# One slot per operation beside the feed-forward, z in place, the high band two slices ahead, and 1/den spread by DMA

**Trace summary.** One profiled execution on the slowest core, in us unless ns is written; L12 is line 12 of the kernel. 1 busy time (PEld: TensorE's weight loads), 2 busy tenths in 40 slices (PEclk: granted clock), 3 DMA queues, 4 the chain that ended last, 5 costly groups with the idle time before them and its releaser, 6 DMA issues.

```text
span 1286.9 us, 19447 instructions
## 1 busy us (share of the span) xinstructions
PE 1238.5 (96%) x6000; PEld 637.3 (50%) x6000; DVE 981.1 (76%) x1921; ACT 688.6 (54%) x1427; POOL 365.6 (28%) x794
## 2 busy tenths in 40 slices
PE   8998899989999999989999999999999999999998
PEld 6876444445444444445444444444444444444443
DVE  7988799959999599975998479946997499935231
ACT  6854653467445763467544663466445663466332
POOL 0025314144132431243241431233132424043101
PEclk9999899999999999999999999999999999999999
DMA  7694610017000320015000220013000400010000
GB/s 244 209 218 93 194 37 33 2 58 222 16 33 24 128 78 25 9 40 175 18 33 9 102 88 26 9 50 131 16 33 24 155 17 33 0 64 2 25 9 33
DMA packets 47269, 87.36 MB, mean 68 GB/s; under 512 B 8400, under 2 KB 24016, under 8 KB 46304
## 3 DMA queue, kind: packets, MB, share of 16 engines
q1 hardware_dynamic: 45472, 81.81, 19.7%
q0 software_dynamic: 1728, 4.72, 2.1%
HBM read 66.04 MB, written 25.19 MB: 71 GB/s over the span
## 4 chain that ended last, share of the span: by engine, by line
PE 38%; issue 20%; DVE 14%; ACT 8%; POOL 8%; DVEq 0%; POOLq 0%; ACTq 0%
PE ps_up L575 6%; PE ps_up L576 6%; PE ps_gate L575 6%; PE ps_gate L576 6%; PE ps_down L593 5%; PE ps_down L594 5%; DVE low L1187 3%; DVE hid L1542 3%; POOL rs L1118 3%; DVE h_f L1555 2%; DVE s_chan L1187 2%; ACT junk L1030 1%; ACT junk_r L845 1%; PE ps_y L559 1%; POOL rs L1115 1%
## 5 line engine op out<-in xcount | busy, mean ns | idle before, releaser
L575 PE MATMUL ps_gate<-x_hi,w 128*128 128x512 f16 x768 | 292.1, 380 | 3.1 <-DVE x_lo L1350 2.4
L575 PE MATMUL ps_up<-x_hi,w 128*128 128x512 f16 x768 | 291.4, 379 | 0.8 <-DVE h_f L1555 0.5
L576 PE MATMUL ps_gate<-x_lo,w 128*128 128x512 f16 x768 | 292.1, 380 | 0.0
L593 PE MATMUL ps_down<-w,hid 128*128 128x512 f16 x768 | 291.9, 380 | 0.0
L594 PE MATMUL ps_down<-w,hid 128*128 128x512 f16 x768 | 291.7, 380 | 0.0
L576 PE MATMUL ps_up<-x_lo,w 128*128 128x512 f16 x768 | 291.3, 379 | 0.0
L1555 DVE SCALAR_TENSOR_TENSOR h_f<-ps_up,h_f 128x512 f32<-128x512 f32 x192 | 130.8, 684 | 148.0 <-ACT h_f L1048 90.0
L1048 ACT ACTIVATE h_f<-ps_gate 128x512 f32<-128x512 f32 x192 | 111.7, 586 | 90.3 <-PE ps_gate L576 90.2
L1040 ACT ACTIVATE hid<-h_f 128x512 f16<-128x512 f32 x192 | 119.8, 624 | 72.2 <-DVE h_f L1555 71.7
L1542 DVE TENSOR_TENSOR hid<-h_f,hid 128x512 f16<-128x512 f32 x192 | 143.5, 748 | 3.3 <-ACT hid L1040 1.5
L575 PEld LDWEIGHTS ps_up<-x_hi,w 128*128 128x128 f16 x768 | 75.3, 98 | 93.6 <-DVE h_f L1555 3.4
(11 more groups left out here) (249 smaller groups left out, 1891.6 us busy)
## 6 DMA issues: line engine op xcount, KB each, us to landing
xt<-x_tok SPq DMA_DIRECT2D x64, 256.0 KB, 2.7
out<-z SPq DMA_DIRECT2D x64, 256.0 KB, 2.0
xa<-x_chan SPq DMA_DIRECT2D x28, 515.0 KB, 5.5
xb<-x_chan SPq DMA_DIRECT2D x7, 2060.0 KB, 8.3
w<-weights POOLq DMA_DIRECT2D x12, 384.0 KB, 11.8
q_in<-q_scratch SPq DMA_DIRECT2D x7, 518.0 KB, 8.2
h_in<-h_scratch SPq DMA_DIRECT2D x7, 518.0 KB, 9.2
h_scratch<-h SPq DMA_DIRECT2D x7, 512.0 KB, 10.9
```

What stands on the lines that cost most here:

```text
L575: pe.matmul(ps_gu[k % 2][g][:, :], w, x1_hi[:, b, c, :], start=(c == 0), stop=False)
L576: mm = pe.matmul(ps_gu[k % 2][g][:, :], w, x1_lo[:, b, c, :], start=False, stop=(c == NC - 1))
L593: pe.matmul(ps_d[t % 2][:, :], h_hi[:, k, t * P:(t + 1) * P], w, start=(k == 0), stop=False)
```

**Old kernel.**

| | before |
|---|---|
| time, median of 3 runs | 1291.25 us |
| time of the profiled execution | 1288.71 us |
| span of the profiled execution | 1286.9 us |
| TensorE busy | 1238.5 us (96%) |
| VectorE busy | 981.1 us (76%) |
| ScalarE busy | 688.6 us (54%) |
| GpSimd busy | 365.6 us (28%) |
| granted TensorE clock, mean | 0.994 of full |

**Task.**

```python
low = x
for _ in range(2):
    l = dwconv(low, h_filter)[:, ::2]
    h = dwconv(low, g_filter)[:, ::2]
    highs.append(h); low = l
q = k = elu(low) + 1                       # 16 heads of 32 channels
kv = einsum('bnhd,bnhe->bhde', k, low)
z = k.sum(axis=1)
num = einsum('bnhd,bhde->bnhe', q, kv)
den = einsum('bnhd,bhd->bnh', q, z)[..., None] + 1e-6
low = num / den
for h in reversed(highs):
    low = dwconv(repeat(low, 2), h_synth) + dwconv(repeat(h, 2), g_synth)
a = layer_norm(x + low, norm_gamma, norm_beta)
x1 = layernorm(x + a)
out = layernorm(x1 + (silu(x1 @ wg.T) * (x1 @ wu.T)) @ wd.T)
```

**Change tried.** Four things are changed together. The table is rewritten with one entry for each single operation of an engine group (`norm2` splits into `centre` and `norm2`, `synth2` into `synth2_high` and `synth2_low`, the tap chains into their taps), and the closing layer norm's steps (`z_mean`, `square`, `z_scale`, `normalise`, `store`) become entries too. The output z is written over x1 instead of into a tile of its own. The load of xb and the high-band taps work two slices ahead. The denominator is computed on 32 partitions for each chunk of 128 channels (eight copies of each of four heads), and DMA copies 1/den to the 128 partitions of `att`, where a matmul with `spread` and a ScalarE copy did so. The loops over slices are unrolled further, since the first slice and the last two differ.

```diff
+AFTER, FIRST = "iteration behind the next", "next iteration, in the first alone"
 BESIDE = {
-    (0, 4): [(LATE, "kv", 0), (LATE, "blocks", 0), (NOW, "norm3", 4), (NOW, "xbeta", 7), (NEXT, "high1", 0)],
-    (0, 5): [(NOW, "norm3", 5), (NOW, "norm1", 6), (NOW, "norm1q", 6)],
...
+    (0, 9): [(NEXT, "dens", 0), (NEXT, "dens_add", 0), (NOW, "norm1", 7), (NOW, "normq", 6),
+             (NEXT, "synth1a", (0, 0))],
+    (0, 10): [(NOW, "normx", 6), (NEXT, "synth2_high", 0), (NOW, "norm1q", 7), (NOW, "centre", 7)],
+    (0, 11): [(NEXT, "attend", 0), (NEXT, "synth2", 1), (NOW, "norm2", 7)],
+    (0, 12): [(NEXT, "attend_kv", 0), (NEXT, "synth2_low", 0), (NEXT, "synth1a", (0, 1))],
+    (0, 12.5): [(NOW, "norm3", 6), (NOW, "store", (0, 0)), (NOW, "z_mean", (0, 0)), (NEXT, "synth1b", (0, 0))],
...
+    (1, 8): [(AFTER, "high1_taps", (0, 1)), (ANA, "band2_taps", (0, 0))],
...
-        z_heads = sb("z_heads", [P, NC, HEADS])
-        spread = sb("spread", [HEADS, NC, P])
-        den = sb("den", [HEADS, QW])
+        z_heads = sb("z_heads", [P, NC, HEAD])
+        den = sb("den", [P, QW])
-        att = sb("att", [P, 2, QW])
+        att = sb("att", [P, NC, QW])
-        z = sb("z", [P, DSUB, C])
...
         def iterations(eng, body):
-            with eng.Fori(0, 2) as i:
-                body(i, 0, True, False)
+            body(0, 0, True, False)
+            body(1, 0, True, False)
             body(2, 0, True, True)
             body(3, 0, False, True)
-            with eng.Fori(PER_BATCH, ITERS - 1) as i:
+            with eng.Fori(PER_BATCH, ITERS - 2) as i:
                 body(i, 1, False, False)
+            body(ITERS - 2, 1, False, False)
             body(ITERS - 1, 1, False, True)
...
+            def dens(j, batch, _):
+                hold(sp, den_step, 2 * (j + 1))
+                for c in ((2, 3, 0, 1) if first(j) else range(NC)):
+                    rows = den[c * HEAD:(c + 1) * HEAD, :]
+                    sp.dma_start(att[:, c, :],
+                                 rows[:, None, :].to_broadcast([HEAD, CHUNK_HEADS, QW])).then_inc(ld_att[c], 16)
...
                 for c in range(NC):
-                    mm = pe.matmul(ps_y[0:HEADS, 0:QW], z_heads[:, c, :], q_in[:, c, :], start=(c == 0),
-                                   stop=(c == NC - 1))
+                    mm = pe.matmul(ps_y[c * HEAD:(c + 1) * HEAD, 0:QW], z_heads[:, c, :], q_in[:, c, :],
+                                   start=True, stop=True)
                 mm.then_inc(den_ready, 1)
             def attend(j, batch, c):
                 if c == 0:
-                    pe.wait_ge(den_step, 2 * (j + 1))
-                    pe.wait_ge(x1_lo_ready, SUBS * j)
                     pe.wait_ge(s_out, SUBS * j)
                 else:
                     pe.wait_ge(att_done, NC * j + c)
-                pe.matmul(ps_y[:, 0:QW], spread[:, c, :], den[:, :], start=True, stop=True)
                 pe.matmul(ps_x[:, 0:QW], kv_blocks[:, c, :], q_in[:, c, :], start=True, stop=True
                           ).then_inc(qk_ready, 1)
...
-            def attend(j, batch, c):
-                act.wait_ge(qk_ready, NC * j + c + 1)
-                act.wait_ge(syn2_step, N_SYN2 * (NC * j + c - 1))
-                nc.scalar.activation(att[:, c % 2, :], ps_y[:, 0:QW], ACT.Copy).then_inc(rden_out, 1)
...
             def attend(j, batch, c):
-                dve.wait_ge(rden_out, NC * j + c + 1)
-                V.tensor_tensor(att[:, c % 2, :], ps_x[:, 0:QW], att[:, c % 2, :], ALU.mult).then_inc(att_done, 1)
+                dve.wait_ge(qk_ready, NC * j + c + 1)
+                dve.wait_ge(ld_att[c], 16 * (j + 1))
+                V.tensor_tensor(att[:, c, :], ps_x[:, 0:QW], att[:, c, :], ALU.mult).then_inc(att_done, 1)
...
-                        V.scalar_tensor_tensor(out=z[:, t, :], in0=ps_d[t % 2][:, :],
+                        V.scalar_tensor_tensor(out=x1[:, b * DSUB + t, :], in0=ps_d[t % 2][:, :],
```

More of the change, by code:

```diff
@@ L83 @@
[L83 to L99, removed]
@@ new lines @@
+    (0, 13): [(ANA, "band2", 0), (NEXT, "synth1a", (1, 0)), (NEXT, "attend_kv", 1)],
+    (0, 13.5): [(NEXT, "attend", 1), (NOW, "normq", 7)],
+    (0, 14): [(NEXT, "synth2_high", 1), (NEXT, "synth2_low", 1), (NEXT, "xbeta", 2), (NOW, "square", (0, 0))],
+    (0, 14.5): [(NEXT, "synth1a", (1, 1)), (NOW, "z_scale", (0, 0)), (AFTER, "xb", 0)],
+    (0, 15): [(NEXT, "synth1b", (0, 1)), (NOW, "store", (0, 1)), (NOW, "normx", 7), (NOW, "norm3", 7),
+              (ANA, "band2", 1)],
+    (0, 15.5): [(NEXT, "synth1a", (2, 0)), (NOW, "square", (0, 1)), (NEXT, "synth1a", (2, 1))],
@@ new lines @@
+    (0, 16): [(NOW, "square", (0, 2)), (NOW, "normalise", (0, 0)), (NEXT, "synth1b", (1, 0))],
+    (1, 0): [(NEXT, "synth1b", (1, 1)), (NEXT, "synth2", 2), (NEXT, "attend_kv", 2), (NOW, "z_mean", (0, 1)),
+             (NOW, "z_scale", (0, 1))],
+    (1, 1): [(NEXT, "synth1a", (3, 0)), (NEXT, "synth1a", (3, 1)), (NOW, "z_mean", (0, 2)), (NEXT, "attend", 2),
+             (NEXT, "synth2", 3), (NOW, "normalise", (0, 1))],
+    (1, 2): [(NEXT, "synth2_high", 2)],
+    (1, 3): [(NEXT, "synth2_low", 2), (NOW, "square", (0, 3)), (NOW, "z_scale", (0, 2))],
@@ new lines @@
+    (1, 4): [(NOW, "z_mean", (0, 3)), (NEXT, "synth2_high", 3), (NOW, "normalise", (0, 2)),
+             (NOW, "normalise", (0, 3)), (NEXT, "synth1b", (2, 0))],
+    (1, 5): [(AFTER, "high1", 0), (NEXT, "synth1b", (2, 1)), (NEXT, "attend", 3)],
+    (1, 6): [(NEXT, "synth2_low", 3), (NEXT, "attend_kv", 3), (NOW, "store", (0, 2))],
+    (1, 7): [(NEXT, "synth1b", (3, 0)), (NOW, "store", (0, 3)), (NOW, "z_scale", (0, 3)), (NEXT, "synth1b", (3, 1))],
+    (1, 8): [(AFTER, "high1_taps", (0, 1)), (ANA, "band2_taps", (0, 0))],
@@ new lines @@
+    (1, 13): [(NEXT, "norm1q", 3), (NEXT, "norm3", 0), (NEXT, "normq", 1), (NOW, "z_mean", (1, 0)),
+              (AFTER, "high1_taps", (0, 2))],
+    (1, 13.5): [(NEXT, "norm2", 2), (NEXT, "norm2", 3), (NEXT, "normx", 1), (NOW, "square", (1, 0)),
+                (ANA, "band2_taps", (2, 0)), (NOW, "store", (1, 0))],
+    (1, 14): [(NEXT, "normq", 2), (ANA, "band2_taps", (2, 1)), (NEXT, "norm3", 1), (NEXT, "normq", 3),
+              (AFTER, "high1", 1)],
+    (1, 14.5): [(ANA, "band2_taps", (3, 0)), (NOW, "z_scale", (1, 0))],
@@ L136, with mixer_ffn @@
 RING = 4
-HEADS = C // HEAD
-def mixer_ffn(nc, x_tok, x_chan, taps, gamma, beta, edge, weights, identity, block_mask, head_mask, head_spread,
-              out):
+CHUNK_HEADS = P // HEAD
+COPIES = HEAD // CHUNK_HEADS
+def mixer_ffn(nc, x_tok, x_chan, taps, gamma, beta, edge, weights, identity, block_mask, head_mask, out):
     q_dram = nc.dram_tensor("q_scratch", [P, BATCHES, NC, SEQ // 4 + 3], F32, kind="Internal").ap()
@@ L248, in mixer_ffn @@
         h1_first, low_first, high1_step = sem("h1_first"), sem("low_first"), sem("high1_step")
-        den_ready, den_step, qk_ready, rden_out, att_done = (sem("den_ready"), sem("den_step"), sem("qk_ready"),
-                                                             sem("rden_out"), sem("att_done"))
+        den_ready, den_step, qk_ready, att_done = sem("den_ready"), sem("den_step"), sem("qk_ready"), sem("att_done")
+        ld_att = [sem(f"ld_att{c}") for c in range(NC)]
         syn2_step, syn1a_step, syn1b_step = sem("syn2_step"), sem("syn1a_step"), sem("syn1b_step")
@@ L345, in beside @@
                     steps[name](i + 1, batch + (1 if last and not analysis else 0), n)
+                elif which is AFTER and not (isinstance(i, int) and i >= ITERS - 2):
+                    steps[name](i + 2, batch, n)
+                elif which is FIRST and first(i):
+                    steps[name](1, 0, n)
                 elif which is ANA and analysis:
@@ L400, in next_bands, with store @@
                 load_bands(j, batch)
-            steps = {"low1": low1, "keys": keys_store, "norm2": after_norm2, "bands": next_bands}
+            def dens(j, batch, _):
[4 more added lines that the diff above has]
+                                 rows[:, None, :].to_broadcast([HEAD, CHUNK_HEADS, QW])).then_inc(ld_att[c], 16)
+            def store(j, batch, at):
+                b, t = at
+                hold(sp, out_done, DSUB * (2 * j + b) + t + 1)
+                sp.dma_start(out[bass.ds((2 * j + b) * BLK + t * P, P), :], x1[:, b * DSUB + t, :]
+                             ).then_inc(st_out[t], 16)
+            steps = {"xa": low1, "keys": keys_store, "norm2": after_norm2, "bands": next_bands, "dens": dens,
+                     "xb": load_xb, "store": store}
             def pro_h2_store(a):
@@ L420, in _ @@
                 load_xa(1, c)
-            for dst, src in ((mask[:, :], block_mask), (head_of[:, :, :], head_mask),
-                             (spread[:, :, :], head_spread), (edge_sb[:, :], edge),
+            for dst, src in ((mask[:, :], block_mask), (head_of[:, :], head_mask),
+                             (edge_sb[:, :], edge),
                              (gamma_b[:, :], gamma), (beta_b[:, :], beta)):
```

(106 more changed lines are left out.)

179 lines of the change are left out of this document (90 added, 89 removed).

**Forecast.** The prediction took TensorE to bound the kernel where the change acts, so only its work and gaps could pay. It summed 1291 - 19.6 (spread products) - 7 (gaps) = 1264 us, range 1246 to 1284.

**After the run.** The kernel now needs 3.8% less time.

The kernel takes 1242.07 us after the change (median of 4 runs, 1239.16 to 1242.78) against 1292.13 us before, measured side by side: a ratio of 0.9618, with a 95% interval of 0.9603 to 0.9633, so 50 us less.

The account below looks back on a forecast made before the run.

Parts of the forecast that it names:

- the term of the order: TensorE's waits in the iterations: single-operation slots, ps_y free of attend and high-band taps moved later win 7 us.
- TensorE bounds the kernel, so only its own work and its 24.4 us of gaps can pay: From 150 to 1200 us: TensorE busy 472.19 of 490 and 553.43 of 560 us, VectorE 419.52 and 414.36.
- 7 us of the 24.4 us of gaps are won: TensorE's gaps from 150 to 1200 us, 17.8 + 6.6 us; x1 transposes wait 14.7 us there for x_lo; 7 us won.
- The products that spread 1/den are 19.6 us: Attention's matmuls spreading 1/den over the partitions: 28 products in 56 records, 19.6 us busy, leave TensorE for the DMA queues.
- The den product stays at about 13.5 us: Attention's denominator product on TensorE: keeps about its 13.5 us, in four column groups instead of one sum.
- The prologue: zero net: First slice's closing chain: four more spread products go, but a DMA's latency stands there; set at zero net.
- The way to the other side that was named: Slot borders, 1 us in some 30 slots, plus each slice's first att waiting for DMA: over 27 us, 1300 us; slower 0.06.

**Why the prediction was right in direction and wrong in size.**

The prediction said 1264 us (range 1246 to 1284): 19.6 us for the products that spread 1/den, 7 us of TensorE's gaps closed by the new order, and nothing for the prologue. The kernel took 1242.07 us against 1292.13, 50 us less. In the profiled executions, which are 45.9 us apart, TensorE's removed work is 26.1 us where 19.6 were forecast, the order 30.6 us (19.8 of gaps, 10.8 of busy time for equal work) where 7 were, and the prologue costs 10.8 us. So the term of the order is the one that was most undersized.

**The main cause.** In the old order VectorE, nearly full in the stretch of a slice that holds attention and synthesis, and ScalarE emptied the feed-forward's PSUM banks no sooner than TensorE with all its old work needed them, so that a TensorE with less work only waited. The new order ended these waits and others, and only so could the work that left TensorE pay. With the denominator's part alone in the old order the kernel took 1298.4 us, 7.5 us more than before (1290.91 in those runs): the iterations lost 26 us of TensorE's busy time and 0.9 us of their length, since TensorE's gaps grew from 30.8 to 55.9 us. Of these, 16.2 us were waits for VectorE (h_f and z) and 9.9 us for ScalarE (h_f), 0.5 us together before the change and 0.8 us after it. In the new order, putting back 17.9 us of that busy time as repeated products cost 17.7 us. And cutting eight taps a slice off VectorE gained 19.4 us in the old order with the new denominator, but 1.4 us in the new one. It took away 12.4 of those 26.1 us. Of the rest 7.1 us are one wait a slice for ScalarE, which has a layer-norm step that waits for GpSimd ahead of h_f in its fixed order.

**"TensorE bounds the kernel, so only its own work and its 24.4 us of gaps can pay", with VectorE set aside as slack: this step failed.** Work taken off TensorE was worth 0.9 us of 26 in the iterations as long as the old order stood. The step was read from busy shares, 96% and 98.8% in the two stretches. In the four tenths of a slice that hold attention and synthesis, VectorE was busy for 53.2 of 56.3 us at the same time (13.97, 13.00, 12.31 and 13.91 us), and the slice kept its length when TensorE's work left it; in the sum over a stretch of several slices the same engine looked slack. The profile of before had a second sign: in the chain that ended last only 38% was TensorE's and 20% issue; it is 81% and 2% after the change. The busy share also hides waiting. A feed-forward product is recorded as 0.38 us while the next starts 0.22 us later, so the records run over short pauses: the same 5,328 records of the iterations add up to 1095.57 us of busy time with the old order and the new denominator, and to 1084.73 us in the new order. Some 3 of these 10.8 us are the clock: with the denominator's part alone the granted clock was 0.51 and 0.50 (1.2 in place of 2.4 GHz) from 283.3 to 286.7 and from 583.7 to 587.1 us, each time beside a wait of TensorE of 2.6 to 2.7 us, and the new order has no such stretch between 151 and 1236 us. The Trainium skill, page "Perfetto Trace Analysis", section "Identifying the Most-Contended Engine", says that matmul busy share is no good measure of how close a kernel is to roofline, because pipelined instructions look smaller in the trace. This case's two busy times for equal records agree that it misleads, though here the records are longer than the distance of their starts.

**"7 us of the 24.4 us of gaps are won": undersized.** In the iterations the gaps fell by 19.8 us (30.8 to 11.0), and more waiting sat inside the busy time. The waits that the prediction wanted to shorten, those of the x1 transposes for x_lo, were 13.2 us in the iterations and are gone, where 7 were counted; 6.0 us of waits for h_mem, a tile that ScalarE writes, are gone as well. That attention left ps_y, one of the reasons given, did not do it: with the denominator's part alone, where ps_y is free of attention too, the x1 transposes waited 14.7 us as before. One piece of the order was measured by itself: with the high band back to one slice ahead the kernel took 1256.43 us, so that move is worth 14.4 us; it takes 12 taps a slice out of VectorE's crowded first block. It did not end the wait of the x1 transposes either, which was 1.5 us there as in the new kernel. How the remaining gain divides between the one-operation slots, z in place and the unrolled loops was not tried, so which of them ended those waits stays open.

**"The products that spread 1/den are 19.6 us": right as work, but not as a term of its own.** The group is gone, and its worth depends on the order, as above.

**"The den product stays at about 13.5 us": wrong by 9 us.** It fell to 4.5 us. Before, four products were summed into the same 16 rows of PSUM one after the other, 1.93 us a slice; after, each writes its own 32 partitions, the four run side by side, and a slice takes 0.64 us. The Trainium skill, page "TensorE: Matmul & The Clock Gate", section "Why this matters for your kernels", says that products of few output rows run concurrently when each output lies at its own 32 partitions, and gives 2.38 times for three of them; four gave 3.0 times here. The kv product, which stood beside the spread, also became shorter without it, 19.7 to 16.8 us in all; no run shows why.

**"The prologue: zero net": wrong by 10.8 us, on the slow side.** The four copies of 1/den took 19.0 us to land in the prologue, since they share the core's 16 DMA engines with 4.7 MB of weights on another queue, and 2.7 us in the median of all of them; VectorE waited 11.1 us. With the weights issued behind these copies, they landed in 7.3 us, the wait was gone, and the kernel took 1234.56 us, with the iterations beginning at 137.3 us (145.3 in the new kernel, 134.5 before). The way to the other side that was named, waits at the slot borders and for att in each slice, did not come: in the iterations VectorE shows no wait for these copies, and TensorE's longest wait is 1.6 us.

**What to carry to other kernels.**

A busy share near 100% does not make an engine the bound: look at the second engine in windows as short as the work's own period, and at the engine's share of the chain that ended last, before counting its saved work one to one. Where two engines are full in the same stretch, work taken off one of them pays only when the other is relieved too, as in this case; moving what can be early into the neighbour's emptier stretch did so here (14.4 us). Putting its long chains into single operations may have done more, but was not measured by itself. Before moving a copy from an engine to DMA, look at what else the DMA engines carry at that moment, not at the median landing time.

**What the runs showed of the hardware that was not expected.**

- Four f32 products with 32 output partitions each, on four column groups, ran in 0.64 us where four summed products took 1.93 us, with each record as long as before (394 ns against 383) and the four starts 7 ns apart in place of 0.22 us.
- A 129.5 KB copy from SBUF to SBUF landed in 2.7 us in the median of the run and in 19.0 us beside a 4.7 MB load on another queue; issued ahead of that load, it landed in 7.3 us.
- In the new order VectorE can be busy for 13.25 to 13.28 us of 13.40 while TensorE stays at 13.40 of 13.40, as these windows of one slice show. VectorE at 99% did not hold up TensorE in this order: 32 us less of its work shortened the iterations by 1.8 us.

```profile
758.80:772.20 13.40, 13.40 (x65) 6.17 (x63) 13.25 (x27) 4.45 (x9) 7.59 (x15) 1.00 0.00 0
772.20:785.60 13.40, 13.40 (x64) 6.26 (x63) 13.27 (x23) 6.00 (x12) 1.47 (x3) 1.00 0.07 22
785.60:799.00 13.40, 13.40 (x64) 6.27 (x63) 13.28 (x27) 7.39 (x14) 1.35 (x3) 1.00 0.61 217
```
